# Cross-attention with image tokens: inverse norms on ScalarE as exp(-ln/2) in place of GpSimd powers

### What is the reference?

```python
q = heads(x @ W_q); k_t = heads(text @ W_k); v_t = heads(text @ W_v)
probs_t  = softmax(q k_t^T * 16**-0.5)
text_out = probs_t v_t
k_ip = heads(ip @ W_k_ip); v_ip = heads(ip @ W_v_ip)
qsem = l2norm(probs_t @ text)           # per head: (positions, 512)
sem  = qsem @ l2norm(ip)^T              # cosine with the 4 image tokens
probs_ip = softmax(q k_ip^T * 16**-0.5 + 0.5 * sem) * spatial_mask
out = (text_out + probs_ip v_ip) @ W_out + b_out + x
# l2norm(v) = v / max(sqrt(sum(v*v)), 1e-12)
```

### What does the change do?

GpSimd no longer computes powers. VectorE clamps the squared norms at 1e-30 (for the whole batch, at step 7), ScalarE takes `Ln` and then `Exp` with scale -0.5 at step 8, and VectorE takes the smaller of that and (reciprocal of the row sum) / 1e-12, which is the reference's floor. One activation table set that holds both functions is loaded ahead. `ip_scores` moves to step 8, `ip_exp` to step 9, `ip_probs` to step 0 of the next pass, one step to two steps earlier than before. On GpSimd `g_blocks` and `divide` move behind `k_blocks`. At the start, the power for the image tokens' norms goes to ScalarE too, the first splits are issued ahead of the loop, and VectorE builds the table `ipn` ahead of the memsets of `ks`.

```diff
+            nc.scalar.preload_act_table_set("natural_log_exp_and_others")
@@ ScalarE
+            def ip_root():
+                act.wait_ge(ip_floor, 1)
+                nc.scalar.activation(ipnorm[:], ipnorm[:], ACT.Ln).then_inc(ip_power, 1)
+                act.wait_ge(ip_power, 1)
+                nc.scalar.activation(ipnorm[:], ipnorm[:], ACT.Exp, scale=-0.5).then_inc(ip_power, 1)
+            def roots(b):
...
+                act.wait_ge(norm2c_done, b + 1)
+                nc.scalar.activation(norm2c[:], norm2c[:], ACT.Ln).then_inc(ln_done, 1)
+                act.wait_ge(ln_done, b + 1)
+                wait(act, rnorm_done, b)
+                nc.scalar.activation(root[:], norm2c[:], ACT.Exp, scale=-0.5).then_inc(root_done, 1)
...
+                    if s == 8:
+                        roots(b - 1)
...
-                    if s == 1:
-                        ip_exp(b - 2)
-                    if s == (1 if b == -2 else 8):
-                        split_context(b + 2)
+                    if s == 8:
+                        high_context(b + 2)
+                    if s == 9:
+                        ip_exp(b - 1)
@@ VectorE
-            def norms(b, part):
...
+            def norms(b):
...
+                dve.wait_ge(yp_done, UNITS * (b + 1))
+                dve.wait_ge(zlo_done, UNITS * (b + 1))
+                v.tensor_scalar(norm2c[:], norm2[b % 2][:], TINY, None, ALU.max).then_inc(norm2c_done, 1)
                 wait(dve, on_done, b)
+                v.reciprocal(rl[:], zlo[b % 2][:, :, N_IP]).then_inc(rl_done, 1)
+            def inverse_norms(b):
...
+                dve.wait_ge(root_done, b + 1)
+                dve.wait_ge(rl_done, b + 1)
+                v.scalar_tensor_tensor(rnorm[:], rl[:], 1.0 / EPS, root[:], ALU.mult, ALU.min
+                                       ).then_inc(rnorm_done, 1)
...
-                    if s == 2:
-                        ip_probs(b - 2)
...
                     if s == 0:
-                        ip_scores(b - 2)
-                    if s == 1 and b > -2:
-                        split_x(b + 2)
+                        ip_probs(b - 2)
+                    if s == 1:
+                        low_x(b + 2)
                     if s == 1 and b == -1:
+                        ip_norms()
+                        ip_diagonal()
                         split_wv_wo()
-                        ip_norms()
+                        ip_table()
                         set_max_columns()
-                        ip_table()
-                    if s == 3:
-                        norms(b - 1, 0)
                     if s == 7:
-                        norms(b - 1, 1)
+                        norms(b - 1)
+                    if s == 8:
+                        inverse_norms(b - 1)
+                        ip_scores(b - 1)
@@ GpSimd
                 low_q(b + 1, Q2)
+                if b == -1:
+                    k_blocks(0)
                 if b > -1:
+                    if is_batch(b - 2):
+                        pool.wait_ge(pip_done, b - 1)
+                if b == -1:
+                    ip_context(0)
+                if b > -1:
+                    k_blocks(b + 1)
                     g_blocks(b)
-                divide(b - 2)
-                k_blocks(b + 1)
-                if b == -1:
-                    ip_root()
-                    ip_context(0)
                 low_q(b + 2, Q01)
-                inverse_norms(b - 1, 0)
                 vip_blocks(b - 1)
-                inverse_norms(b - 1, 1)
-                split_context(b + 2)
+                low_context(b + 2)
+                divide(b - 1)
                 ip_context(b + 2)
```

More of the change, by code:

```diff
@@ L35 @@
 EPS = 1e-12
+TINY = 1e-30
 P = 128
@@ L58 @@
 STACK_DMAS = 2 * PARTS
-NORM_POSITIONS = (FIRST[2], UNITS)
-NORMS = len(NORM_POSITIONS)
 Q01, Q2, K_ROWS, K_TRANSPOSED, VG, PIP, TILE2, TILES01, OUT0, OUT1 = range(10)
@@ L97, in cross_attention @@
         smask = sb("smask", [P, QB])
-        expo = sb("expo", [P, 1])
         ipnorm = sb("ipnorm", [P, 1])
@@ L138, in cross_attention @@
         sip = [sb(f"sip{i}", [P, QB * H, N_IP]) for i in range(3)]
-        floor2, norm2c, rnorm, rl = (sb(n, [P, QB * H]) for n in ("floor2", "norm2c", "rnorm", "rl"))
+        norm2c, root, rnorm, rl = (sb(n, [P, QB * H]) for n in ("norm2c", "root", "rnorm", "rl"))
         cosn = sb("cosn", [P, QB * H, N_IP])
@@ L190, in cross_attention @@
         ip_power, ip_diag, ip_spread_mm = sem("ip_power"), sem("ip_diag"), sem("ip_spread_mm")
-        preset, expo_set, ip_squared = sem("preset"), sem("expo_set"), sem("ip_squared")
+        preset, ip_squared = sem("preset"), sem("ip_squared")
         ip_norm_mm, ip_k_mm, ip_v_mm = sem("ip_norm_mm"), sem("ip_k_mm"), sem("ip_v_mm")
@@ L205, in cross_attention @@
         q_low, g_spread, ip_tables = sem("q_low"), sem("g_spread"), sem("ip_tables")
-        split_hi, x_split, oT_done = sem("split_hi"), sem("x_split"), sem("oT_done")
+        x_high, c_high, x_split, oT_done = sem("x_high"), sem("c_high"), sem("x_split"), sem("oT_done")
         context_low, context_twice = sem("context_low"), sem("context_twice")
-        floor_done, rl_done, norm2c_done, rnorm_done, on_done = (
-            sem("floor_done"), sem("rl_done"), sem("norm2c_done"),
+        norm2c_done, ln_done, root_done, rl_done, rnorm_done, on_done = (
+            sem("norm2c_done"), sem("ln_done"), sem("root_done"), sem("rl_done"),
             sem("rnorm_done"), sem("on_done"))
@@ L249, in heads_of @@
             return t[:].rearrange("p (q h) z -> p q h z", q=QB)[:, :, 2 * pair:2 * pair + 2]
[L251 to L255, removed]
         @block.sync
@@ L536, in _ @@
                         ip_values()
-                    if b == -1 and s == 3:
+                    if b == -1 and s == 2:
                         ip_spread()
@@ L629, in bank_piece, with split_first, high_x, high_context @@
                          ).then_inc(oT_done, 1)
-            def split_x(b):
-                if not is_batch(b):
+            def split_first():
+                act.wait_ge(x_in[0], 16)
+                copy(xhi[:], xT[0][:]).then_inc(x_high, 1)
+                act.wait_ge(c_in[0], 16)
+                copy(chi[:, :, 0:T], cT[0][:, :, 0:T]).then_inc(c_high, 1)
+            def high_x(b):
+                if not is_batch(b) or b == 0:
                     return
                 act.wait_ge(x_in[b % 2], 16 * (b // 2 + 1))
[L636 to L642, removed]
+                act.wait_ge(*mm_of(Q2, b - 1))
+                copy(xhi[:], xT[b % 2][:]).then_inc(x_high, 1)
+            def high_context(b):
+                if not is_batch(b) or b == 0:
                     return
                 act.wait_ge(c_in[b % 2], 16 * (b // 2 + 1))
-                if b:
-                    act.wait_ge(*mm_of(VG, b - 1))
-                copy(chi[:, :, 0:T], cT[b % 2][:, :, 0:T]).then_inc(split_hi, 1)
+                act.wait_ge(*mm_of(VG, b - 1))
+                copy(chi[:, :, 0:T], cT[b % 2][:, :, 0:T]).then_inc(c_high, 1)
             def exp_unit(b, u):
@@ L678, in exp_transposed @@
                                      ACT.Exp).then_inc(probT_ready, 1)
+            def roots(b):
+                if not is_batch(b):
+                    return
+                act.wait_ge(norm2c_done, b + 1)
[3 more added lines that the diff above has]
+                nc.scalar.activation(root[:], norm2c[:], ACT.Exp, scale=-0.5).then_inc(root_done, 1)
             def ip_exp(b):
@@ L687, in _ @@
             split_wq()
+            split_first()
             BEFORE_EXP = (K_TRANSPOSED, PIP, TILE2)
@@ L700, in _ @@
                     if s == 0:
-                        split_x(b + 2)
+                        high_x(b + 2)
                     exp_transposed(*unit(b, s - 6))
-                    if s == 1:
-                        ip_exp(b - 2)
-                    if s == (1 if b == -2 else 8):
-                        split_context(b + 2)
+                    if s == 8:
+                        high_context(b + 2)
+                    if s == 9:
+                        ip_exp(b - 1)
                     if b == -2 and s == 3:
@@ L711, in _ @@
                         ip_values()
+                        ip_root()
                         split_wv_wo()
-                    if b == -1 and s == 3:
+                    if b == -1 and s == 2:
                         ip_spread()
@@ L761, in ip_norms, with ip_diagonal @@
                                 ALU.subtract).then_inc(vip_ready, 1)
-                dve.wait_ge(ip_power, 1)
+            def ip_diagonal():
+                dve.wait_ge(ip_power, 2)
                 dve.wait_ge(consts_in, N_CONSTS)
@@ L828, in y_times_p @@
                 wait(dve, yp_done, UNITS * b + u)
-                if u in (0, FIRST[2]):
-                    wait(dve, norm2c_done, NORMS * (b - 2) + 1 + FIRST.index(u) // 2)
+                if u == 0:
+                    wait(dve, norm2c_done, b - 1)
                 for q in range(QB):
```

(33 more changed lines are left out.)

### What does the profiler show before the change?

One profiled execution on the slowest core, in us unless ns is written; L12 is line 12 of the kernel. 1 busy time (PEld: TensorE's weight loads), 2 busy tenths in 40 slices (PEclk: granted clock), 3 DMA queues, 4 the chain that ended last, 5 costly groups with the idle time before them and its releaser, 6 DMA issues. The chain is left out here.

```text
span 1003.5 us, 24790 instructions
## 1 busy us (share of the span) xinstructions
PE 894.0 (89%) x6698; PEld 849.0 (85%) x6698; DVE 802.4 (80%) x4071; ACT 749.1 (75%) x2633; POOL 622.1 (62%) x551
## 2 busy tenths in 40 slices
PE   5379899999999999999999999999999999998994
PEld 4268888988889989888899898889899988898883
DVE  3537888888888888888888888888888888888882
ACT  3168877877888778778887887788778777887750
POOL 2236766676667666766666677667666766676451
PEclk9579999999999999999999999999999999999996
DMA  7334444444544444445444434544444445433210
GB/s 247 91 98 116 123 115 108 99 127 127 137 126 124 121 107 102 125 133 134 124 124 118 102 107 127 139 129 123 124 109 101 124 126 139 125 98 100 79 38 26
DMA packets 71258, 116.50 MB, mean 116 GB/s; under 512 B 15360, under 2 KB 45520, under 8 KB 71120
## 3 DMA queue, kind: packets, MB, share of 16 engines
q1 hardware_dynamic: 70592, 114.75, 42.4%
q10 hardware_dynamic: 528, 0.17, 0.1%
HBM read 41.79 MB, written 10.81 MB: 52 GB/s over the span
## 5 line engine op out<-in xcount | busy, mean ns | idle before, releaser
L661 ACT ACTIVATE prob<-scoresP,nm 128x116 f32<-128x116 f32 x1280 | 356.1, 374 | 0.0
L525 PE MATMUL yP<-rhs,probT 116*128 116x138 f32 x2560 | 353.8, 280 | 1.5 <-DVE zlo L846 1.4
L525 PEld LDWEIGHTS yP<-rhs,probT 116*128 116x128 f32 x2560 | 323.8, 189 | 3.9 <-issue 2.6
L835 DVE SCALAR_TENSOR_TENSOR yp<-yP,prob 128x116 f32<-128x116 f32 x1280 | 277.5, 272 | 35.2 <-PE yP L525 35.1
L1103 POOL TENSOR_TENSOR rnorm<-norm2c,expo 128x24 f32<-128x24 f32 x64 | 226.3, 3536 | 108.4 <-DVE norm2c L878 104.4
L677 ACT ACTIVATE probT<-stP 116x512 f32<-116x512 f32 x320 | 195.6, 611 | 57.1 <-PE stP L511 57.1
L802 DVE TENSOR_REDUCE nm<-scoresP 128x4 f32<-128x464 f32 x320 | 203.0, 635 | 41.2 <-PE scoresP L486 38.0
L511 PE MATMUL stP<-qs,ks 100*116 100x256 f32 x640 | 141.1, 302 | 17.3 <-ACT nmT L670 11.5
L486 PE MATMUL scoresP<-ks,qs 96*128 96x240 f32 x640 | 135.7, 293 | 5.7 <-ACT prob L661 4.2
L399 PE MATMUL sharedP<-xhi,Wqhi 128*128 128x256 f32 x288 | 86.2, 305 | 40.5 <-DVE y_both L945 31.1
L658 ACT COPY sip<-scoresP 128x16 f32<-128x16 f32 x320 | 57.1, 178 | 85.3 <-DVE nm L802 85.2
(11 more groups left out here) (131 smaller groups left out, 1852.5 us busy)
## 6 DMA issues: line engine op xcount, KB each, us to landing
xT<-in_xt SPq DMA_DIRECT2D x32, 384.0 KB, 3.3
qs<-qhi SPq DMA_DIRECT2D x128, 96.0 KB, 2.1
ks<-kdhi SPq DMA_DIRECT2D x128, 90.0 KB, 2.1
xn_both<-in_x SPq DMA_DIRECT2D x32, 320.0 KB, 4.6
out_y<-y_both SPq DMA_DIRECT2D x32, 320.0 KB, 2.3
qs<-qhi SPq DMA_DIRECT2D x128, 64.0 KB, 2.5
cT<-in_ctxt SPq DMA_DIRECT2D x32, 240.0 KB, 3.4
ks<-kdhi SPq DMA_DIRECT2D x128, 60.0 KB, 2.0
```

What stands on the lines that cost most here:

```text
L525: last = mm(yP[u % 2][:, q, h * YW:(h + 1) * YW], probT[:, u % 2, h, q * P:(q + 1) * P], rhs[b % 2][:, PAIR_AT[u], h * ZW:h * ZW + YW], st ...
L661: last = nc.scalar.activation(prob[:, u, k, :], sc[:, k, 0:T], ACT.Exp, bias=nm[:, u // HALF, k // 2, k % 2, u % HALF:u % HALF + 1])
L835: last = v.scalar_tensor_tensor(yp[:, 2 * q + h, :], yP[u % 2][:, q, at:at + T], 1.0, prob[:, u, 2 * q + h, :], ALU.mult, ALU.mult, accum_ ...
```

### How fast was the old version?

| | |
|---|---|
| time, median of 3 | 1004.73 us (1003.27 to 1007.23) |
| profiled execution, its own time | 1005.32 us |
| its span | 1003.5 us |
| TensorE matmul, busy | 894.0 us (89%) |
| VectorE, busy | 802.4 us (80%) |
| ScalarE, busy | 749.1 us (75%) |
| GpSimd, busy | 622.1 us (62%) |
| of it the powers (line 1103) | 226.3 us, 64 at 3536 ns |
| granted TensorE clock, mean | 0.973 of full speed |
| TensorE busy, 400 to 600 us | 187.40 of 200 us, clock 1.00 |
| TensorE busy, 25 to 50 us | 7.98 of 25 us, clock 0.57 |

### Did it help?

Change in run time: +1.0%.

The changed kernel is slower: 1015.35 us median of 6 runs (1010.40 to 1019.14) against 1004.0 us (1002.88 to 1008.41), ratio 1.010 with a 95% interval of 1.0062 to 1.0139. The forecast was 985 us. The profiled execution took 1018.5 us, one of the longer ones, with a span of 1016.5 us.

What follows compares the result with a forecast made beforehand. TensorE was taken to bound the middle, idling mainly for VectorE's late output add. From 1004.7 us the forecast took 12 us for the middle, 5.5 for the start and 2.5 for the tail: 985 us, between 968 and 1000.

Steps and rivals of the forecast that it cites:

- the price of the new place: Products ahead of the next batch's row maxima: TensorE may wait about 0.7 us at step 0; net middle gain 0.4 us a batch.
- GpSimd idle at step 8: With the powers gone, the cosine product at step 8 takes 0.33 us, not 1.21: about 1.15 us a batch, not all expected.
- VectorE bound from step 8 to step 2: VectorE works without a break there, so its output add comes late and TensorE waits 1.15 to 1.2 us a batch.
- Powers on ScalarE cost nothing in the middle: The extra ScalarE work, two operations on 40 columns, fits in ScalarE's idle quarter.
- The ends: Start: table before memsets, first row maximum near 48.5 us, 5.5 us won; tail: shorter wait for last power, about 2.5 us.
- The slower way that the forecast named: VectorE's step 8 work starves the pipeline, TensorE waits over 2 us at step 0, about 1023 us; slower by over 0.5%: 0.06.

### Why was the prediction wrong?

**What set the outcome.** The change puts a VectorE block of 2.4 us (inverse norms, cosines, maximum, shift) ahead of the first row maximum of the next batch. ScalarE idles 2.03 us for that maximum. Its copy of the transposed row maxima of the batch before, and behind that the emptying of the bank with the last tile of q, stand behind the exponentials that need that maximum. So TensorE stops 1.30 us in every batch; set against the kernel before, the product behind this stop starts 1.55 us later and the next one another 0.20. Against that stands the old stop for the output add, which the change does remove and which gives 1.40 us back. The usual batch goes from 28.83 to 29.25 us, about 11 us over 27 batches, and a few uneven batches cost some 6.6 us more in the profiled run; the ends gave back about 5. With the block moved behind that row maximum, and its exponential and probabilities one step later, the kernel took 998.7 us instead of 1015.4 us (ratios to the kernel before 0.9928 and 1.010), and 986.3 us (0.9824) when GpSimd's division was moved too.

**The step that failed: the price of the new place.** The forecast gave the middle of the run a gain of 0.4 us a batch, 12 us in all; it lost 17.9 us over 27 batches of the profiled run. The forecast had the link in words ("the products now stand ahead of the next batch's row maxima") and charged 0.7 us of waiting at step 0, less than the old wait of 1.15 us. The wait comes one step earlier, at step 9, and is 1.30 us. Two things were left out. ScalarE works in order, and the forecast counted only the exponentials that TensorE waits for, not what else stands behind them: the copy of the row maxima and then the emptying of the bank. When the copy alone was put ahead, TensorE waited 1.35 us for the bank instead and the kernel still took 1007.5 us (1.0031). And the block was sized as if it ran undisturbed.

**GpSimd idle at step 8: wrong.** The forecast expected the cosine product to run undisturbed at step 8 once the powers had left. But GpSimd's subtraction for the context's low part runs there, and already did in the kernel before, at the same distance, 1.61 us, behind the start of the output add:

```profile
535.17 0.49 DVE L945 TENSOR_TENSOR y_both<-sharedP,xn_both 128x320 f32<-128x320 f32 x1 [0.20 <-PE sharedP L399]
...
536.78 1.18 POOL L1025 TENSOR_TENSOR clo<-cT,cvhi 128x464 fp32r<-128x464 f32 x1 [1.60 <-ACT cvhi L647]
```

The last operation of the block has a median of 1.11 us in the changed kernel and 0.33 us undisturbed; the cosine product, which had 1.21 us before, now has 0.33. The collision moved from one operation to another inside the block. The Trainium skill, page "SBUF — State Buffer", section "Who interferes with whom", says that a VectorE instruction with two SBUF inputs contends with a GpSimd instruction that reads SBUF, and that the later one blocks until the first is done. The trace agrees: GpSimd's subtraction runs from 543.51 to 544.69 us and the VectorE operation, started at 543.76 us, ends at 544.87 us.

**VectorE bound from step 8 to step 2: wrong.** The forecast took VectorE's unbroken work before the output add as the cause of its lateness, and every saving on it as TensorE's gain. The work was not unbroken: before the row sums VectorE already waited 0.29 us for ScalarE's exponential. With the block, its exponential, the probabilities and GpSimd's division in their old places and the powers on ScalarE, the cosine product did fall from 1.21 to 0.33 us and VectorE's busy time by 35 us, while the wait for the output add stayed 32.3 us. The add comes behind the row sums of the image tokens, and these waited for the exponential: the wait before them grew from 0.29 to 0.53 us, and one of 0.33 us for TensorE's products came ahead of it. ScalarE showed no pause from 562.0 us until after that exponential (566.01 to 566.37 us). In the changed kernel the probabilities no longer stand between ScalarE's exponential and the add; that this is what removed the output wait is read from the order of the streams, and no run moved the probabilities alone.

**Powers on ScalarE cost nothing in the middle: right.** In the kernel just described (the block and the division in their old places, the powers on ScalarE) a batch takes 28.88 us against 28.83 us before. The two activations take 0.31 and 0.24 us a batch and no table load came between them: each kernel has one load, of 1283 ns. The Trainium skill, page "ScalarE: Activation LUTs", section "Table sets: the hidden batching unit", says that the set chosen here holds both functions, so that logarithm and exponential need one load; the trace agrees.

**The ends: right in kind.** The first row maximum starts at 46.71 us instead of 54.47 us, 7.8 us earlier; the forecast said 48.5 us, which would be 6.0 us, and entered 5.5 us. TensorE's wait of 12.8 us at the first V product fell to 5.5 us, but a wait of 4.9 us for the copies of q came behind it, and by the fourth V product 3.3 us were left. From 50 to 75 us more of the time was at half clock (mean granted clock 0.69 against 0.77 before). The start is uneven: in five other profiled kernels with the same edits at the start the fourth V product came at 117.0 to 124.7 us (122.7 us in the changed one, 126.0 us before), with a mean clock of 0.57 to 0.84 from 25 to 50 us. So one run doesn't size this term. The tail gives 1.6 us, where 2.5 were forecast. In the kernel with the block in its old steps the middle took 1.9 us more than before the change, and the whole was still 0.7% faster (996.8 us), so in that kernel the gain lies at the ends.

**The slower way that the forecast named** (the block at step 8 starves the pipeline, TensorE waits over 2 us at step 0, 1023 us; a chance of 0.06 for slower by over 0.5%) had the right mechanism, put the wait one step too late and made it too large.

**Open.** No run moved the division to its old place with the block left at step 8, so what its place costs the changed kernel isn't known; GpSimd waits there 0.3 us a batch. The half-clock spells in the middle come in some runs and not in others; the changed kernel's runs spread over 9 us, those of the kernel before over 5.5 us. Moving the store and the loads behind the row maxima took most of the transfer waits away (11.3 to 2.6 us) and left the time at 1012.5 us.

### What carries over to other kernels?

Before moving a block to an earlier slot, name the first thing that now stands behind it on its engine, and follow that through every engine that works in order. What counts is all that the next engine owes behind the late item, not the item alone. A stall ended by an engine that looks saturated isn't proof that this engine's busy time sets it. Look for the wait inside its busy stretch: here a saving ahead of that wait only lengthened the waits. To size a stop, compare the starts of the same instructions in both kernels, not only the listed waits. When one operation is removed from an engine, look at what else already runs beside the slot that is to be filled.

### What did the runs show that I had not expected?

A wait placed at the end of one pass of the helper engine was worth about 100 us. GpSimd's division needs only an old row sum, but it also waited for the end of VectorE's block. With the block at step 0 of the next pass, where the kernel before had it, this held GpSimd up to 3.7 us, then the q parts, then SyncE's queue (in one batch 17 issues of about 0.6 us each stood between the late q parts and the row maxima, 535.67 to 546.35 us), and TensorE waited 75.7 us for the transfers of the row maxima: 1100.0 us, in a range of 1081 to 1110. With nothing but the division moved to its old place this kernel took 996.8 us.

Rare stalls came together with a lower clock. In the changed kernel TensorE waited 2.23 us for a transfer, until 211.13 us, and from about 212.2 us the granted clock was at its lower level. The windows of the kernel after (length, then PE, PEld, DVE, ACT, POOL busy, then the clock, the DMA share and GB/s):

```profile
209.00:212.00 3.00, 0.87 (x7) 0.88 (x8) 1.40 (x3) 1.03 (x3) 0.46 (x1) 1.00 0.55 141
...
213.00:216.00 3.00, 3.00 (x11) 2.68 (x10) 1.36 (x11) 0.32 (x2) 0.00 (x0) 0.56 0.36 87
216.00:220.00 4.00, 4.00 (x33) 3.99 (x32) 2.83 (x15) 3.24 (x14) 0.00 (x0) 1.00 0.01 1
```

A mean of 0.56 is 1.2 GHz for nearly the whole stretch; before and after it stands at 2.4 GHz. The batch with the stop took 31.2 us between V products, and the next, in which the slow stretch falls, 30.7 us. The regular stops of 1.30 us a batch brought no such fall, nor did one of 1.49 us that ended at 535.66 us: from 400 to 600 us the clock was 1.00. In the kernel whose store and residual loads are issued behind the row maxima, stops of 2.01 and 1.46 us were each followed by such a fall. The length of a stop alone does not tell.
